# Position columns in two 32-row groups per head, and four-head chunks for the first group of the first batch

## The chip, the cores and the metric

The kernel runs as one program on all 8 cores of one Trainium2 chip. Each core computes two of the 16 batch rows by itself; the cores share nothing but the memory that the inputs come from. The metric is the device time of the slowest core in microseconds (us). PE is the matrix engine, DVE the vector engine, ACT the scalar engine, POOL the general engine, SP the engine that issues most DMAs. ACT, DVE and POOL work each through its own list of instructions strictly in order; so does PE with its matmuls.

## The reference

One layer of attention and one mixture-of-experts layer, each with a layernorm ahead of it and behind it (cut to what matters here):

```python
def attention(x, Wq, Wk, Wv, Wproj, q_rms_w, k_rms_w, omega, u):   # x: batch, 512 tokens, 128; 16 heads of 64
    q, k, v = ((x @ W).reshape(B, T, H, D) for W in (Wq, Wk, Wv))
    q, k = rmsnorm(q, q_rms_w), rmsnorm(k, k_rms_w)
    u_n = u / maximum(norm(u), 1e-6)
    gate = softplus(einsum('bthd,hd->bht', k, u_n) / sqrt(D))
    bias = -max(i - j, 0) * (softplus(omega) * slopes)[h] * gate[j]
    scores = einsum('bihd,bjhd->bhij', q, k) / sqrt(D) + where(i >= j, bias, -inf)
    return einsum('bhij,bjhd->bihd', softmax(scores), v).reshape(B, T, H * D) @ Wproj
x = x + layernorm(attention(layernorm(x), ...))
x = x + layernorm(moe(layernorm(x), ...))        # 16 experts, 4 kept, and a shared one
```

## The kernel before

A core has two batch rows, worked one behind the other and overlapped (t = 0 and 1 in the code). The 16 heads form 8 pairs; a pair is one **slot** (m = 0 to 7) of `iteration(t)`. The 512 tokens are four tiles of 128. Products of float32 inputs are made of three matmuls on a high and a low part (`split_product`, L935).

What a slot holds on PE: `first_units` (L972) forms the scores of the pair against key tiles 0 and 1, six pairs of 64-row matmuls for the two heads (`products`, L948) and then four 32-row matmuls that add the position bias (`positions`, L964); then come the products of probabilities with values of the pair of the slot before (`pv`, L995, 40 matmuls per head that the trace shows as 80 rows for a pair), the transposes of the next pair's queries and keys ("tq", "tk"), of finished outputs ("ty"), the scores against key tiles 3 and 2 (`third_unit`), and behind it pieces of other work. A piece is a row of the tables `PROLOGUE`, `FIRST_SLOTS` and `SECOND_SLOTS` (L24 to L46): "qk0" and "qk1" are the projections of keys (i = 0 to 3) and queries (i = 4 to 7) of one token tile for the first or second group of eight heads, "v0" and "v1" those of the values, "gl" the gate logits, "al" the transposes of a group's position columns. All engines walk the same tables, so a table row moves on every engine. Pieces share a ring of four PSUM banks in the order of the tables: a piece waits until the piece four rows ahead of it has been read out (`free_bank`, L927).

Around a "qk" piece stands this chain: PE projects; ACT squares the chunk (`square`, L757) and copies it (`evacuate_chunk`, L748); DVE sums the squares per head (`square_sums`, L1424); after four chunks DVE forms means (`mean_squares`), ACT takes logarithm and exponential (`roots`, L671), DVE corrects the root (`root_fixed`, L1369) and scales the pair's queries and keys (`scale_pair`, L1433, a 0.6 us instruction for each). After the transpose ACT makes the high part (`high_q`, `high_k`, L704, L713) and DVE the low part (`low_q`, `low_k`, L1411, L1418).

The position bias is a product of six bf16 columns per key (three parts of two numbers) with rows that depend on the query's position alone. `alibi_columns` (L1458) makes the columns on DVE in seven dependent steps from the gate, behind ACT's `softplus` (L725). They stand in `al`, 64 columns per token tile: head b of a pair in columns 32b to 32b+31. "al" turns them with eight transposes per group (L1051, L1052), twice, into rows 0 to 63 and again into rows 64 to 127, and ACT copies the result to `alT` (`alibi_turned`, L718). The rows `alQ` are made on POOL (`alibi_row_pattern`, L574); POOL also splits the later weights (`split_w1`, L593) and masks probabilities (`mask`, L579).

Ahead of slot 0 stands a prologue: layernorm of the first row, its transposes, all eight "qk0" chunks, the gate weights (sixteen matmuls of two columns, L923), "gl", four "v0" pieces, the first pair's transposes and "al". The first layernorm waits for the input.

## Time and profile before

| | before |
|---|---|
| median of 3 runs | 245.31 us (244.81 to 246.0) |
| the profiled execution | 245.05 us |
| its span on the slowest core, first to last instruction | 243.3 us |
| spans of the eight cores | 241.6 to 243.3 us |
| PE busy | 224.9 us (92% of the span) |
| PE weight loads busy | 186.9 us (77%) |
| DVE busy | 175.8 us (72%) |
| ACT busy | 144.2 us (59%) |
| POOL busy | 59.0 us (24%) |

All times of the trace are from the start of the span of the slowest core (core 7). Outside the span lie 245.05 - 243.3 = 1.75 us. Matmuls are pipelined: the duration of one is longer than the distance to the next, so distances between starts tell what a matmul costs. The profile lists a granted clock for PE: 1.00 is 2.4 GHz, 0.50 is 1.2 GHz.

### The profile page before, as it was taken

What the parts mean: (1) busy time and instruction counts of PE and PEld (TensorE: products, weight loads), DVE (VectorE), ACT (ScalarE), POOL (GpSimd) and SP (SyncE); (2) the same over time, 40 slices, a digit from 0 to 9 for tenths busy, and PEclk for the clock granted to TensorE, in tenths of its full rate; (3) what the DMA queues carried; (4) which work ended last, traced back from release to release, by engine and by line L of the source; (5) the groups of instructions that cost most, each with busy time, mean ns of one, the idle gap of its engine ahead of it and who ended that gap; (6) DMA issues with size and microseconds to landing.
All of it is one profiled execution on the core that took longest, in us unless ns stands there. A gap on an engine that the chain in (4) does not pass through costs nothing.

```text
span 243.3 us, 6708 instructions; the slowest of 8 cores (241.6 to 243.3 us)
## 1 busy us (share of the span) xinstructions
PE 224.9 (92%) x2691; PEld 186.9 (77%) x2691; DVE 175.8 (72%) x492; ACT 144.2 (59%) x312; POOL 59.0 (24%) x114
## 2 busy tenths in 40 slices
PE   0598899999999999899999999999999999999992
PEld 0387578878778788687898788877868888998892
DVE  2676868949876758877717894788597668579864
ACT  2496698886878879659817768746445131423220
POOL 2450392330221320203302322403032012100062
PEclk9997999999999999999999999999999999999999
DMA  5799001000000000000000000000000000000002
GB/s 130 205 302 274 7 1 46 3 0 3 4 0 3 4 1 3 0 5 0 3 0 3 1 3 3 4 0 3 3 0 3 4 0 0 3 0 0 4 5 82
DMA packets 5230, 6.76 MB, mean 28 GB/s; under 512 B 880, under 2 KB 3312, under 8 KB 5200
## 3 DMA queue, kind: packets, MB, share of 16 engines
q1 hardware_dynamic: 4992, 6.32, 9.2%
q8 instruction: 21, 0.34, 0.6%
q14 instruction: 9, 0.07, 0.1%
q10 hardware_dynamic: 208, 0.02, 0.1%
HBM read 5.82 MB, written 0.52 MB: 26 GB/s over the span
## 4 chain that ended last, share of the span: by engine, by line
PE 66%; DVE 16%; ACT 8%; issue 4%; POOL 3%; DMA 2%; POOLq 0%; ACTq 0%; DVEq 0%
PE ps_work L1012 15%; PE ps_scores L960 13%; PE ps_work L937 6%; PE ps_work L944 5%; PE ps_work L939 5%; PE ps_work L938 5%; PE ps_work L1153 3%; PE ps_work L1094 3%; PE ps_scores L969 3%; ACT probs L701 2%; PE ps_work L1020 2%; PE ps_scores L1162 2%; DMA xin<-in_x 2%; ACT sq L763 1%; DVE ssq L1428 1%
## 5 line engine op out<-in xcount | busy, mean ns | idle before, releaser
L589 POOL TENSOR_SCALAR_AFFINE_SELECT probs<-probs 128x384 f32<-128x384 f32 x64 | 31.8, 529 | 102.7 <-ACT probs L701 102.7
L701 ACT ACTIVATE probs<-ps_scores 128x384 f32<-128x384 f32 (+1 forms) x96 | 43.7, 535 | 21.2 <-PE ps_scores L969 21.1
L1012 PEld LDWEIGHTS ps_work<-v,probs 128*64 128x64 f32 x1280 | 38.7, 138 | 4.1 <-issue 3.0
L1012 PE MATMUL ps_work<-v,probs 128*64 128x66 f32 x1280 | 40.9, 223 | 0.6 <-DVE th L1606 0.5
L1428 DVE TENSOR_REDUCE ssq<-sq 128x8 f32<-128x512 f32 x32 | 21.5, 681 | 9.4 <-ACT sq L763 9.1
L960 PE MATMUL ps_scores<-q_lo,k_hi 64*128 64x256 f32 (+2 forms) x128 | 24.2, 372 | 0.2 <-ACT probs L701 0.2
L1441 DVE TENSOR_TENSOR qk<-qk,rms 128x512 f32<-128x512 f32 x32 | 23.5, 772 | 0.1
L937 PE MATMUL ps_work<-w_lo,xT_hi 128*128 128x512 f32 x48 | 22.1, 460 | 0.9 <-ACT xT_hi L796 0.9
L763 ACT ACTIVATE sq<-ps_work 128x512 f32<-128x512 f32 x32 | 19.9, 621 | 3.3 <-PE ps_work L939 1.9
L960 PE MATMUL ps_scores<-q_hi,k_hi 64*128 64x256 f32 (+2 forms) x128 | 20.9, 320 | 0.0
L960 PE MATMUL ps_scores<-q_hi,k_lo 64*128 64x256 f32 (+2 forms) x128 | 20.9, 321 | 0.0
L753 ACT ACTIVATE qk<-ps_work 128x512 f32<-128x512 f32 x32 | 20.1, 629 | 0.0
L938 PE MATMUL ps_work<-w_hi,xT_lo 128*128 128x512 f32 x48 | 20.0, 416 | 0.0
L939 PE MATMUL ps_work<-w_hi,xT_hi 128*128 128x512 f32 x48 | 19.9, 415 | 0.0
L960 PEld LDWEIGHTS ps_scores<-q_lo,k_hi 64*128 64x128 f32 x128 | 12.1, 184 | 8.6 <-issue 6.9
L944 PE MATMUL ps_work<-consts,qk 128*128 128x128 f32 x128 | 18.1, 283 | 0.6 <-DVE qk L1441 0.6
L1414 DVE SCALAR_TENSOR_TENSOR q_lo<-ps_work,wqk,q_hi 128x512 fp32r<-128x512 f32 x16 | 12.0, 748 | 8.5 <-ACT q_hi L711 8.4
L711 ACT ACTIVATE q_hi<-ps_work,wqk 128x512 fp32r<-128x512 f32 x16 | 11.1, 693 | 8.6 <-PE ps_work L944 8.6
L944 PEld LDWEIGHTS ps_work<-consts,qk 128*128 128x128 f32 x128 | 14.3, 144 | 2.2 <-issue 1.4
L1408 DVE TENSOR_TENSOR y_pair<-ps_work,rsum 128x256 f32<-128x256 f32 x32 | 13.6, 425 | 2.1
L937 PEld LDWEIGHTS ps_work<-w_lo,xT_hi 128*128 128x128 f32 x48 | 9.8, 205 | 4.1 <-issue 1.4
L960 PEld LDWEIGHTS ps_scores<-q_hi,k_hi 64*128 64x128 f32 x128 | 12.2, 184 | 0.7
(216 smaller groups left out, 460.4 us busy)
## 6 DMA issues: line engine op xcount, KB each, us to landing
hT<-in_gate_up_T SPq DMA_DIRECT2D x3, 256.0 KB, 7.2
dn<-in_down_T SPq DMA_DIRECT2D x1, 576.0 KB, 9.2
xin<-in_x SPq DMA_DIRECT2D x2, 256.0 KB, 3.3
hT<-in_Wk SPq DMA_DIRECT2D x2, 256.0 KB, 5.7
hT<-in_Wq SPq DMA_DIRECT2D x2, 256.0 KB, 6.0
hT<-in_Wv SPq DMA_DIRECT2D x2, 256.0 KB, 6.1
probs<-in_WkT SPq DMA_DIRECT2D x1, 512.0 KB, 5.9
wp<-in_Wproj SPq DMA_DIRECT2D x1, 512.0 KB, 9.3
```

Source lines behind the costliest of these rows:

```text
L589: last = pool.affine_select(out=v, in_=v, compare_op=ALU.is_ge, fill=0.0, base=0, pattern=[[0, len(cols)], [1, P]], channel_multiplier=-1)
L701: act.activation(pr[2 * (m % 2) + b][:, c0:c0 + n], ps_s[(3 * m + k) % 2][b][:, skipped:skipped + n], ACT.Exp).then_inc(exp_ready, 1)
L753: act.activation((k_tok if is_k(i) else q_tok)[:, tile_of(i), g * HG:(g + 1) * HG, 0:D], bank(t, kind, i)[:, :].rearrange("p (h d) -> p h ...
L763: act.activation(sq[i % 2][:, :], bank(t, kind, i)[:, :], ACT.Square).then_inc(sq_ready, 1)
L937: pe.matmul(dst, lhs_hi, rhs_lo, start=True, stop=False)
L938: pe.matmul(dst, lhs_lo, rhs_hi, start=False, stop=False)
L939: return pe.matmul(dst, lhs_hi, rhs_hi, start=False, stop=True)
L944: last = pe.transpose(dst[:, n * P:(n + 1) * P], tok[:, n, 2 * m:2 * m + 2, :].rearrange("p h d -> p (h d)"), ident[:, :])
L960: pe.matmul(ps_s[n_unit % 2][b][:, c:c + n], lhs[half_of(b), keys], rhs[half_of(b), queries], start=c == 0 and lhs is kh and rhs is ql, st ...
L1012: last = pe.matmul(y[rows_, i * P:i * P + VW], pr[h % 4][:, at:at + P // 2], vg[g][:, j, c:c + VW], start=(j == 0), stop=(j == i))
L1428: dve.tensor_reduce(ssq[:, 1 - is_k(i), tile_of(i), :], sq[i % 2][:, :].rearrange("p (h d) -> p h d", d=D), AX_X, ALU.add).then_inc(ssq_re ...
L1441: dve.tensor_tensor(tokens, tokens, rms[:, g, :, 1 - is_q, in_group].unsqueeze(3).to_broadcast([P, NT, 2, D]), ALU.mult).then_inc(q_scaled ...
```

## The change

1. **Layout of the position columns.** Head b of a pair now starts at column 64b of a token tile's 128 columns. Tiles lie 160 columns apart in `al`, and odd tiles are read 32 columns earlier, so that after one full transpose per tile the columns of even tiles stand in rows 0 to 31 (head 0) and 64 to 95 (head 1), those of odd tiles in rows 32 to 63 and 96 to 127, and zeros elsewhere. "al" is four transposes instead of eight. `first_units` uses the 32-row groups 64b (tile 0) and 64b+32 (tile 1). `third_unit` uses a head's whole 64 rows, the same rows as its products; the zeros add nothing.
2. **Value rows** are 65 columns per head instead of 66 (`VW`).
3. **Four-head chunks.** For the first group of the first batch row a "qk0" chunk is two token tiles by four heads: six matmuls of 256 columns instead of three of 512. Chunks 0 and 1 are keys, 2 and 3 queries of heads 0 to 3; chunks 4 to 7 the same for heads 4 to 7. The prologue has chunks 0 to 5 and "v0" 0; chunks 6 and 7 and "v0" 1 to 3 move into slot 0, behind the third unit. The pieces of the second group move back in the tables: slot 0 has five pieces behind its third unit instead of three, slots 1, 2 and 3 four instead of three.
4. **The rest.** Heads 4 to 7 get their own means, roots, gates, columns and turn ("ar" in slot 1, behind "qk1" 0) under new names `rest_...`. Slot 2 waits for their turned columns.
5. **Order in the prologue.** Both halves of the gate weights run behind chunk 3; "tk" of pair 0 stands ahead of "gl"; "al" of the first heads stands on PE behind the products of slot 0's first units; `tq` 0 on DVE between two steps of the columns.
6. **POOL and SP.** The load of the position rows is issued ahead of the second half of the weights; POOL splits k1 after the first columns are ready and does the other two splits and two row patterns behind the masks of slots 0 and 1.

ACT ahead of slot 0. Squares (`sq`) and copies (`qk`) of chunks with the first logarithm and exponential; before:

```order
L763 ACTIVATE sq<-ps_work 128x512
L753 ACTIVATE qk<-ps_work 128x512
L763 ACTIVATE sq<-ps_work 128x512
L753 ACTIVATE qk<-ps_work 128x512
L763 ACTIVATE sq<-ps_work 128x512
L753 ACTIVATE qk<-ps_work 128x512
L763 ACTIVATE sq<-ps_work 128x512
L753 ACTIVATE qk<-ps_work 128x512
L763 ACTIVATE sq<-ps_work 128x512
L753 ACTIVATE qk<-ps_work 128x512
L675 ACTIVATE ms_log<-msq 128x32
L677 ACTIVATE ms_inv<-ms_log 128x32
```

The same place with the change:

```order
L830 ACTIVATE sq<-ps_work 128x512
L816 ACTIVATE qk<-ps_work 128x2x256
L830 ACTIVATE sq<-ps_work 128x512
L816 ACTIVATE qk<-ps_work 128x2x256
L830 ACTIVATE sq<-ps_work 128x512
L711 ACTIVATE ms_log<-msq 128x4x4
L713 ACTIVATE ms_inv<-ms_log 128x4x4
L816 ACTIVATE qk<-ps_work 128x2x256
L830 ACTIVATE sq<-ps_work 128x512
L816 ACTIVATE qk<-ps_work 128x2x256
L711 ACTIVATE ms_log<-msq 128x4x4
L713 ACTIVATE ms_inv<-ms_log 128x4x4
```

The roots of the keys moved from behind the fifth chunk to behind the third square, and those of the queries, formerly behind all eight chunks and the first key transpose, to behind the fourth chunk.

PE in slot 1, from the positions of the third unit on (the rows with `w_lo` and `w_hi` are the pieces behind it); before:

```order
L969 MATMUL ps_scores<-alibi_queries,alibi_keys 128x256 x2
L937 MATMUL ps_work<-w_lo,xT_hi 128x512
L938 MATMUL ps_work<-w_hi,xT_lo 128x512
L939 MATMUL ps_work<-w_hi,xT_hi 128x512
L937 MATMUL ps_work<-w_lo,xT_hi 128x512
```

The same place with the change:

```order
L1047 MATMUL ps_scores<-alibi_queries,alibi_keys 128x256 x2
L1017 MATMUL ps_work<-w_lo,xT_hi 128x512
L1018 MATMUL ps_work<-w_hi,xT_lo 128x512
L1019 MATMUL ps_work<-w_hi,xT_hi 128x512
L1138 MATMUL ps_work<-ident_bf,alibi_tok 128x128 x4
L1017 MATMUL ps_work<-w_lo,xT_hi 128x512
```

The transposes of the rest's columns now stand between the first and the second of the slot's pieces, with three pieces behind them. DVE in the same slot, from the low parts of the pair; before:

```order
L1414 SCALAR_TENSOR_TENSOR q_lo<-ps_work,wqk,q_hi 128x512
L1421 TENSOR_TENSOR k_lo<-ps_work,k_hi 128x512
L1441 TENSOR_TENSOR qk<-qk,rms 128x4x128 x2
L1428 TENSOR_REDUCE ssq<-sq 128x8
L1367 TENSOR_SCALAR msq<-ssq 128x32
```

and with the change:

```order
L1535 SCALAR_TENSOR_TENSOR q_lo<-ps_work,wqk,q_hi 128x512
L1542 TENSOR_TENSOR k_lo<-ps_work,k_hi 128x512
L1640 SCALAR_TENSOR_TENSOR gz<-gz,gsp 128x4x4
L1642 TENSOR_TENSOR w_gate<-gz,w_alibi 128x4x4
L1645 TENSOR_TENSOR w_gate<-w_gate,consts 128x4x4
L1648 CAST alibi_tok<-w_gate 128x4x2x2 x2
L1653 TENSOR_TENSOR alibi_rest<-w_gate,alibi_tok 128x4x4 x2
L1656 CAST alibi_tok<-alibi_rest 128x4x2x2 x2
L1659 TENSOR_TENSOR alibi_tok<-alibi_rest,alibi_tok 128x4x2x2 x2
L1575 TENSOR_TENSOR qk<-qk,rms 128x4x128 x2
L1554 TENSOR_REDUCE ssq<-sq 128x8 x4
L1468 TENSOR_SCALAR msq<-ssq 128x32
```

The seven steps of the rest's columns moved in between the pair's low keys and the scaling of a later pair, and four sums of squares stand in a row behind them. In slot 2 ACT has, from the copy of the turned outputs (`yT`) to the roots of the queries, two chunks before and four with the change; before:

```order
L739 ACTIVATE yT<-ps_work 128x512
L763 ACTIVATE sq<-ps_work 128x512
L753 ACTIVATE qk<-ps_work 128x512
L763 ACTIVATE sq<-ps_work 128x512
L753 ACTIVATE qk<-ps_work 128x512
L675 ACTIVATE ms_log<-msq 128x32
```

and with the change:

```order
L799 ACTIVATE yT<-ps_work 128x512
L830 ACTIVATE sq<-ps_work 128x512
L820 ACTIVATE qk<-ps_work 128x512
L830 ACTIVATE sq<-ps_work 128x512
L820 ACTIVATE qk<-ps_work 128x512
L830 ACTIVATE sq<-ps_work 128x512
L820 ACTIVATE qk<-ps_work 128x512
L830 ACTIVATE sq<-ps_work 128x512
L820 ACTIVATE qk<-ps_work 128x512
L711 ACTIVATE ms_log<-msq 128x32
```

The logarithm, on which the scaling of pair 4 and slot 3 wait, moved two chunks back. The core of the diff:

```diff
-PROLOGUE = [("xT", 0)] + [("qk0", i) for i in range(8)] + [("gl", 0), ("tk", 0), ("v0", 0), ("v0", 1), ("tq", 0)]
-PROLOGUE += [("v0", 2), ("v0", 3), ("al", 0)]
+PROLOGUE = [("xT", 0), ("qk0", 0), ("qk0", 1), ("qk0", 2), ("qk0", 3), ("tk", 0), ("gl", 0), ("qk0", 4), ("tq", 0)]
+PROLOGUE += [("qk0", 5), ("v0", 0), ("al", 0)]
 FIRST_SLOTS = [
-    [("tq", 1), ("tk", 1), ("qk1", 0), ("qk1", 1), ("qk1", 2)],
-    [("tq", 2), ("tk", 2), ("qk1", 3), ("qk1", 4), ("qk1", 5)],
-    [("tq", 3), ("tk", 3), ("ty", 0), ("qk1", 6), ("qk1", 7), ("v1", 0)],
-    [("tq", 4), ("tk", 4), ("ty", 1), ("v1", 1), ("v1", 2), ("v1", 3), ("al", 1)],
+    [("tq", 1), ("tk", 1), ("qk0", 6, -1), ("qk0", 7, -1), ("v0", 1, -1), ("v0", 2, -1), ("v0", 3, -1)],
+    [("tq", 2), ("tk", 2), ("qk1", 0), ("ar", 0), ("qk1", 1), ("qk1", 2), ("qk1", 3)],
+    [("tq", 3), ("tk", 3), ("ty", 0), ("qk1", 4), ("qk1", 5), ("qk1", 6), ("qk1", 7)],
+    [("tq", 4), ("tk", 4), ("ty", 1), ("v1", 0), ("v1", 1), ("v1", 2), ("v1", 3), ("al", 1)],
...
-    VW = D + 2
+    VW = D + 1
...
-        al = sb("alibi_tok", [P, NT, 2 * AL * PAIRS // 2], BF16)
+        GROUP = AL * PAIRS // 2
+        AL_STEP = P + GROUP
+        al = sb("alibi_tok", [P, NT * AL_STEP - GROUP], BF16)
...
+                products(t, m, 1)
+                if t == 0 and m == 0:
+                    piece(-1, "al", 0)
                 if m % 4 == 0:
                     pe.wait_ge(alT_ready, nth(t, 0, 2, m // 4))
+                if t == 0 and m == 2:
+                    pe.wait_ge(rest_alT_ready, 1)
...
-                        positions(t, m, k, k, UNITS[k][0], b).then_inc(scores_ready, 1)
+                        at = b * D + k * GROUP
+                        positions(t, m, k, UNITS[k][0], b, slice(at, at + GROUP)).then_inc(scores_ready, 1)
...
-                        last = positions(t, m, 2, 0, j, b)
+                        last = positions(t, m, 2, j, b, half_of(b))
...
-                        last = pe.transpose(w.bitcast(BF16)[0:P // 2, n * P:(n + 1) * P], al[:, n, :], ident_b[:, :])
-                        last = pe.transpose(w.bitcast(BF16)[P // 2:P, n * P:(n + 1) * P], al[:, n, :], ident_b[:, :])
+                        at = n * AL_STEP - n % 2 * GROUP
+                        last = pe.transpose(w.bitcast(BF16)[:, n * P:(n + 1) * P], al[:, at:at + P], ident_b[:, :])
...
+                    if t == -1:
+                        half, is_q, n = first_chunk(i)
...
+                        for k in range(2):
+                            tokens = slice((n.start + k) * P, (n.start + k + 1) * P)
+                            last = split_product(w[:, k * BANK // 2:(k + 1) * BANK // 2], xT_hi[:, tokens], xT_lo[:, tokens],
+                                                 w_hi[:, w0:w0 + BANK // 2], w_lo[:, w0:w0 + BANK // 2])
...
+            def rest_roots():
+
+                act.wait_ge(rest_msq_ready, 2)
+                act.activation(rest_log, rest_msq, ACT.Ln).then_inc(rest_act_step, 1)
+                act.wait_ge(rest_act_step, 1)
+                act.activation(rest_inv, rest_log, ACT.Exp, scale=-0.5).then_inc(rest_inv_ready, 1)
...
+                            if t == 0 and m == 1:
+                                alibi_columns(-1, 1, 0, rest=True)
...
-                for n, (k, g) in enumerate(W_CHUNKS[FAST_CHUNKS:]):
-                    if n == EARLY_SPLITS:
-                        pool.wait_ge(rows_in, 16)
-                        alibi_row_pattern(0)
-                        pool.wait_ge(alibi_ready, 1)
-                        for m in range(1, PAIRS // 2):
-                            alibi_row_pattern(m)
-                    split_w1(n, k, g)
+                split_w1(0, "v", 0)
+                pool.wait_ge(rows_in, 16)
+                alibi_row_pattern(0)
+                pool.wait_ge(alibi_ready, 1)
+                split_w1(1, "k", 1)
+                alibi_row_pattern(1)
```

## Rows read from the trace of the kernel before

**Rows 1.** Busy time in slot 1: stretch, its length, busy us (instructions), PE clock, DMA.

```profile
34.90:43.80 8.90, 8.84 (x132) 6.98 (x131) 8.03 (x15) 7.21 (x16) 4.14 (x8) 1.00 0.11 31
```

**Rows 2.** Timeline of ACT, prologue: start, us, engine, line, operation, count [idle before].

```profile
14.58 0.60 ACT L763 ACTIVATE sq<-ps_work 128x512 f32<-128x512 f32 x1 [0.19 <-PE ps_work L939]
...
17.63 0.23 ACT L675 ACTIVATE ms_log<-msq 128x32 f32<-128x32 f32 x1
...
26.56 0.69 ACT L711 ACTIVATE q_hi<-ps_work,wqk 128x512 fp32r<-128x512 f32 x1 [0.59 <-PE ps_work L944]
...
28.45 0.59 ACT L723 ACTIVATE alibi_keys<-ps_work 128x512 bf16<-128x512 bf16 x1
```

**Rows 3.** Timeline of DVE, prologue, from the scaled queries to the low queries.

```profile
25.06 0.69 DVE L1441 TENSOR_TENSOR qk<-qk,rms 128x512 f32<-128x512 f32 x1
25.67 0.18 DVE L1482 SCALAR_TENSOR_TENSOR gz<-gz,gsp 128x32 f32<-128x32 f32 x1
...
27.68 0.74 DVE L1414 SCALAR_TENSOR_TENSOR q_lo<-ps_work,wqk,q_hi 128x512 fp32r<-128x512 f32 x1
```

**Rows 4.** Timeline of PE, prologue and the first scores of slot 0.

```profile
20.83 1.35 PE L1083 MATMUL ps_work<-wg,xT 128*128 128x16 f32 x8 [0.94 <-DVE wg L1362]
...
28.48 0.50 PE L960 MATMUL ps_scores<-q_lo,k_hi 64*128 64x512 f32 x2
...
29.90 0.39 PE L969 MATMUL ps_scores<-alibi_queries,alibi_keys 32*128 32x512 bf16 x4
```

**Rows 5.** Busy time by stretch on core 7, columns as in Rows 1.

```profile
21.40:24.70 3.30, 3.30 (x14) 2.91 (x14) 1.28 (x6) 1.46 (x7) 0.00 (x0) 0.50 0.80 275
```

**Rows 6.** The same on core 4.

```profile
23.40:26.80 3.40, 3.18 (x10) 2.23 (x9) 3.09 (x16) 2.17 (x6) 0.00 (x0) 0.50 0.01 2
```

**Rows 7.** Timeline of PE, slot 1: third unit, then three pieces.

```profile
40.34 0.39 PE L960 MATMUL ps_scores<-q_lo,k_hi 64*128 64x256 f32 x2
...
41.50 0.50 PE L937 MATMUL ps_work<-w_lo,xT_hi 128*128 128x512 f32 x1
...
42.30 0.40 PE L937 MATMUL ps_work<-w_lo,xT_hi 128*128 128x512 f32 x1
...
43.00 0.40 PE L937 MATMUL ps_work<-w_lo,xT_hi 128*128 128x512 f32 x1
```

**Rows 8.** Timeline of DVE: behind the low keys of slot 1; first column step of slot 3.

```profile
42.00 1.60 DVE L1441 TENSOR_TENSOR qk<-qk,rms 128x512 f32<-128x512 f32 x2
...
60.03 0.18 DVE L1482 SCALAR_TENSOR_TENSOR gz<-gz,gsp 128x32 f32<-128x32 f32 x1
```

**Rows 9.** Timeline of POOL, slot 3: the masks.

```profile
60.79 1.65 POOL L589 TENSOR_SCALAR_AFFINE_SELECT probs<-probs 128x384 f32<-128x384 f32 x4 [7.98 <-ACT probs L701]
```

**Rows 10.** Timeline of PE, slot 3 and the start of slot 4.

```profile
54.69 2.55 PE L1012 MATMUL ps_work<-v,probs 128*64 128x66 f32 x80
57.23 1.23 PE L944 MATMUL ps_work<-consts,qk 128*128 128x128 f32 x8
...
62.94 0.22 PE L1051 MATMUL ps_work<-ident_bf,alibi_tok 128*64 128x128 bf16 x1 [0.44 <-DVE alibi_tok L1499]
...
63.28 0.50 PE L960 MATMUL ps_scores<-q_lo,k_hi 64*128 64x512 f32 x2
```

**Rows 11.** Timeline of ACT, slot 2: the two squares of the slot.

```profile
52.66 0.59 ACT L763 ACTIVATE sq<-ps_work 128x512 f32<-128x512 f32 x1
...
53.62 0.61 ACT L763 ACTIVATE sq<-ps_work 128x512 f32<-128x512 f32 x1
```

**Rows 12.** Timeline of PE, end of the third unit of slot 1.

```profile
40.91 0.28 PE L960 MATMUL ps_scores<-q_hi,k_lo 64*128 64x256 f32 x2
41.02 0.28 PE L960 MATMUL ps_scores<-q_hi,k_hi 64*128 64x256 f32 x2
41.23 0.34 PE L969 MATMUL ps_scores<-alibi_queries,alibi_keys 32*128 32x128 bf16 x4
```

**Rows 13.** Timeline of the weight loads at the same place.

```profile
41.23 0.11 PEld L969 LDWEIGHTS ps_scores<-alibi_queries,alibi_keys 32*128 32x128 bf16 x4
```

More of the change, by code:

```diff
@@ L101, in offset @@
         return 1
-    if t == 0 and kind in ("ty", "pv"):
+    if t == 0 and kind in ("ty", "pv", "ar"):
         return 0
@@ L109, in v_on_scalar, with first_chunk @@
 def v_on_scalar(t, kind, i):
-    return t != 0 or kind == "v1" and i > 0
+    return t == 1 or t == 0 and kind == "v1" and i > 0 or t == -1 and i >= FIRST_V_ON_SCALAR
+def first_chunk(i):
+    half, rest = divmod(i, 4)
+    is_q, n = divmod(rest, 2)
+    return half, is_q, slice(2 * n, 2 * n + 2)
 def nth(t, off, per, i):
@@ L818, in prologue @@
                 omega_softplus()
[L819 to L825 removed]
+                piece(-1, "xT", 0)
+                piece(-1, "qk0", 0)
+                piece(-1, "qk0", 1)
+                square(-1, 1, "qk0", 2)
+                roots(-1, 1, 0, 0)
+                evacuate_chunk(-1, "qk0", 2)
+                piece(-1, "qk0", 3)
+                roots(-1, 1, 0, 1)
+                piece(-1, "tk", 0)
+                softplus(-1, 1, 0)
+                piece(-1, "qk0", 4)
+                piece(-1, "tq", 0)
+                piece(-1, "qk0", 5)
+                piece(-1, "al", 0)
             def iteration(t):
@@ L962, in products, with positions @@
                     c += n
[L964 to L967 removed]
+            def positions(t, m, k, j, b, rows_):
                 end = sum(max(WIDTH[i], MIN_COLS) for i in UNITS[k][:UNITS[k].index(j) + 1])
@@ L1689, in iteration @@
                     late_scale = any(is_q and g == pair // (PAIRS // 2) for g, is_q in done_in(t, m))
-                    for kind, i in others(t, m):
-                        piece(t, kind, i)
+                    for at, kind, i in others(t, m):
+                        piece(at, kind, i)
+                        if (at, kind, i) == (-1, "qk0", 7):
+                            rest_mean_squares()
                         if kind == "tk":
+                            if t == 0 and m == 1:
+                                alibi_columns(-1, 1, 0, rest=True)
                             if t == 0 and m == 3:
@@ L1696, in iteration @@
                                 alibi_columns(t, 1, 0)
-                            if t + after < B and not late_scale:
+                            if t + after < B and not late_scale and (t, m) != (0, 0):
                                 scale_pair(t, after, pair, 1)
```

305 lines of the change are left out of this document (207 added, 98 removed).

## The prediction

> **What bounds the kernel now.** I read the busy shares first, then the busy time slot by slot, then the timelines of PE, ACT and DVE side by side where the change moves work. The reader is to see in the stretches that PE has hardly a gap once the first scores run: 8.84 of 8.90 us in slot 1 [rows 1]. From the first positions at 29.90 [rows 4] on, work for PE is therefore time, and what is moved out of the prologue comes back in full unless PE waits where it lands. In the prologue it is the other way round: PE starts late, runs for one stretch at half clock (0.50, that is 1.2 GHz, at 21.4 to 24.7 us [rows 5]), and the first scores wait for a chain ACT, DVE, PE, ACT, DVE: the roots of the queries come after eight chunks, scaling at 25.06, high part at 26.56, low part at 27.68, products at 28.48 [rows 2 to 4]. So the question is how much earlier this chain ends, and how much of that the slots pay back.
>
> The sum is made against the profiled execution, 245.05 us, of which 243.3 is the span of core 7. It lies 0.26 under the median of the three runs.
>
> **The head start.** The squares keep their place: the third is at 14.58 [rows 2] with either kind of chunk, since six matmuls of 256 columns are as many columns as three of 512. What follows at once now is the logarithm of the keys, about 15.1 instead of 17.63 [rows 2]. With logarithm and exponential 0.5, the third sum in front on DVE, root 0.6 and scaling 0.69 (a duration as in [rows 3]) the first keys are scaled near 17.1. The queries follow: fourth sum and mean to 18.0, and DVE then waits for "gl", which PE reaches behind the gate weights and the key transposes at about 17.7; with 0.9 to 1.35 us for "gl" (its 1.35 lay half in the slow stretch [rows 4, 5]) the root of the queries ends near 19.5 and scaling starts at 19.6 instead of 25.06 [rows 3]. The high part starts 1.5 after that (25.06 to 26.56 [rows 2, 3]), the low part 0.75 after the high one, products 0.8 after the low one (27.68 to 28.48 [rows 3, 4]): 22.65 instead of 28.48, 5.8 us earlier.
>
> The positions do not gain all of it. Before, ACT's copy of the turned columns (28.45, 0.59 us [rows 2]) lay under the products. Now PE turns the columns behind the products: 22.65 + 1.42 (28.48 to 29.90 [rows 4]) = 24.1, then 0.3 for four transposes, 0.3 of hand-over and 0.59 of copy: positions at 25.3 instead of 29.90. That is 4.6. It assumes full clock. PE's work from 15.3 to 18.6 (two-column and 16-column matmuls, four transposes) is of the sort that stood ahead of the slow stretch before, so I count one such stretch here too: 0.45 on "gl" and some 0.15 on the query transposes lie on the chain. I take **4.0**; bounds 4.6 (none) and 2.4 (it lasts over chunk 5, "v0" and the products, 0.70 + 0.70 + 1.42 us of PE doubled, less what waits there anyway; core 4 had a slow stretch to 26.8 [rows 6]).
>
> **What the slots pay back.** A projection piece costs PE 0.70 (42.30 to 43.00 [rows 7]).
> - Slot 0 has five pieces behind the third unit instead of three: 1.4. ACT and DVE keep up there: ACT has two chunks and two copies instead of three chunks.
> - Slots 1, 2 and 3 have one piece more each: 2.1. The extra turn "ar" costs about 0.3 (the eight of slot 3 took 0.34, 62.94 to 63.28 [rows 10]).
> - **A wait of PE in slot 1.** The columns of the rest are made on DVE behind the low keys. These end 1.66 after PE's transposes (40.34 to 42.00 [rows 7, 8]). The seven steps then took 2.0 until DVE was free again in the prologue (25.67 to 27.68 [rows 3]), about 2.3 until PE could turn, and 2.9 in slot 3 (60.03 to 62.94 [rows 8, 10]), where POOL's masks run beside them [rows 9], as they will here; half as many heads take perhaps 0.2 off. PE needs only the third unit and one piece to get there, 1.16 + 0.80 (40.34 to 42.30 [rows 7]), 1.86 with the saving below. The wait is 1.66 + 2.3 to 2.9 - 0.2 to 0 - 1.86 = 1.9 to 2.7; I take 2.3. Three pieces stand behind it on PE, and slot 2 behind them.
> - **A wait in slot 3.** Pair 4 is scaled after the last square of slot 2: square at 53.62 [rows 11], transposes at 57.23 [rows 10], 3.61 later, just when PE came from "pv". With four chunks in slot 2 ACT makes that square two chunks later, 2 x 0.96 (52.66 to 53.62 [rows 11]) = 1.9, and PE comes 0.70 later: a wait of 1.2. The wait for the columns of the second group there (0.44 [rows 10]) has one more piece in front and shrinks to 0.1: -0.35.
>
> Together 1.4 + 2.1 + 0.3 + 2.3 + 1.2 - 0.35 = 6.95.
>
> On SP one load goes ahead of three others; the first of those (k1) is wanted on PE only in slot 1. On POOL the splits and patterns move behind the masks of slots 0 and 1, and what waits for them (a piece or a position one to two slots later) has several us of cover; if that went, the price would be a split's 1.9 us. Both I count at nothing.
>
> **What the tiles save.** In a third unit pairs of products start 0.11 apart (40.91, 41.02), but the 32-row positions start 0.21 after the last pair, at 41.23 [rows 12]. With the same 64 rows as the products they can start at the next step: 0.10 for each of 16 third units, 1.6. Lower bound 0, if the change from float32 to bf16 alone costs the same pause, which no row separates; the nearest row, 41.23, speaks for the tile. By the Trainium skill, "TensorEngine Tiling (Array Packing)", section Tiling Modes, changing the tiling mode drains the engine, while changing the tile alone does not; the trace agrees with a pause of 0.10. Another page speaks against the change: by "TensorE: Matmul & The Clock Gate", Part 3, weights load beside a running matmul only into other row groups, so loads into the rows that the products still use would have to wait. The trace differs: the four loads for 32-row positions start within 0.11 us [rows 13], though the second pair loads into the rows that the first pair is using. By the page the saving would be gone and about 0.1 more lost per unit.
>
> The value columns: a pair's "pv" takes 2.54 (54.69 to 57.23 [rows 10]); 65/66 of it saves 0.04, times 16 = 0.6 if the columns set the pace, nothing if the weight loads do. I take 0.3. Three remaining turns of columns with four transposes instead of eight: 0.1 each of 0.34, 0.3 (0 to 0.5). The 32-row positions in the first units change rows but not tile size: nothing.
>
> By the Trainium skill, "SBUF — State Buffer", section Who interferes with whom, a DVE instruction with two inputs in SBUF and a GpSimd instruction that reads it block each other. The trace agrees: seven steps took 2.9 beside masks and 2.3 without. By that page the wait in slot 1 would be at its upper end, 2.7, and the sum 0.4 higher.
>
> **How the numbers follow.** 6.95 - 4.0 - 1.6 - 0.3 - 0.3 = +0.75, so 245.05 + 0.75 = **245.8 us**, within 0.5% (1.2 us, about what a measurement of this kernel can tell from no change). With the small bounds (wait 1.9 to 2.7, "pv", turns, head start 3.5 to 4.6) this case lies between 244.6 and 246.8.
>
> Rivals:
> - *The slow clock lasts* (slower). Place: PE from 18 to 25 us. It decides when half clock still holds at the first products (22.65). Head start 2.4 instead of 4.0: 247.4. For it speaks that PE's work is thinner there than before and core 4's stretch [rows 6]; the slowest of eight cores counts. Chance 0.15.
> - *The third units save nothing*, since the pause is that of the type: 247.4. Chance 0.08.
> - *Loads wait for their rows*, the page's rule: 245.8 + 1.6 + 1.6 = 249.0. The rows speak against it. Chance 0.03.
> - *The waits are covered* (faster). The clock stays full (4.6), the columns are ready at the lower bound (1.9), savings are at their upper ends (1.65, 0.6, 0.5), and ACT uses PE's wait in slot 1 to work ahead, so that the wait in slot 3 is 0.5: 245.05 + 5.85 - 7.35 = 243.6. Against it: ACT's squares in slot 2 begin behind PE's third unit, whenever that comes. Chance 0.19.
>
> The forecast has the rest, 0.55; 0.46 of that lies within 0.5% and 0.09 above. Faster by over 0.5%: 0.19; same: 0.46; slower: 0.09 + 0.15 + 0.08 + 0.03 = 0.35. A range from 243.6 to 248.2 leaves out half of the fast case, the page's rule and the ends where several bounds meet, less than 2 in 10.
>
> **What would show it.** First positions near 25.3 to 26 us (step one); "ar" on PE with an idle time near 2.3 released by DVE; slot 2 starting about where it did (43.8); the query transposes of slot 3 waiting about 1.2 for a scaling; positions of third units 0.11 behind the last products instead of 0.21; "pv" at 2.50 to 2.54. Wrong would make it: "ar" without a wait, an ACT that isn't late in slot 2, or a PE that waits in slot 0, which I count as full.

## The result and the profile after

The changed kernel takes 252.13 us (median of 4 runs, 251.92 to 253.9) against 245.06 beside it: 1.030 times as long, with a 95% interval of 1.026 to 1.033. The forecast was 245.8, the range ended at 248.2. The profiled execution took 252.11 us, its span on the slowest core, now core 3, is 250.4.

The loss lies in five slots. Slots are measured from one first score to the next, in the changed kernel on core 3, before on core 7, each among the slowest of its execution. The columns of these two groups are the stretch, its length, PE's busy time (with its instructions), the granted clock, the DMA share and GB/s. After:

```profile
8.00:24.78 16.78, 14.71 (x77) 0.80 0.92 262
24.78:33.65 8.87, 8.04 (x67) 1.00 0.04 14
33.65:47.30 13.65, 11.03 (x137) 0.90 0.08 21
47.30:57.42 10.12, 10.12 (x137) 0.97 0.01 2
57.42:70.75 13.33, 10.48 (x141) 1.00 0.01 2
70.75:80.73 9.98, 9.60 (x139) 1.00 0.01 2
```

Before, slots 0 to 4:

```profile
28.48:34.93 6.45, 6.30 (x49) 1.00 0.02 4
34.93:43.79 8.86, 8.79 (x130) 1.00 0.11 31
43.79:52.95 9.16, 9.16 (x136) 1.00 0.01 2
52.95:63.28 10.33, 9.89 (x142) 1.00 0.01 2
63.28:72.89 9.61, 9.61 (x141) 1.00 0.01 2
```

The reader is to see two things. PE, which had hardly a gap before, stands still in slot 1 (13.65 long, 11.03 busy) and in slot 3 (13.33, 10.48). And the clock is below 1.00 in the prologue, slot 1 and slot 2. Against the prediction, step by step (the predicted sum of each slot is made from the terms of the text ahead):

| | predicted | measured |
|---|---|---|
| first scores | -5.2 | 24.78 - 28.48 = -3.70 |
| slot 0 | +2.5 | 8.87 - 6.45 = +2.42 |
| slot 1 | +3.2 | 13.65 - 8.86 = +4.79 |
| slot 2 | +0.6 | 10.12 - 9.16 = +0.96 |
| slot 3 | +1.3 | 13.33 - 10.33 = +3.00 |
| slot 4 | -0.1 | 9.98 - 9.61 = +0.37 |
| the rest | -1.5 | (250.4 - 80.73) - (243.3 - 72.89) = -0.74 |
| together | +0.8 | +7.10 |

**Prologue.** PE's timeline on core 3; the rows answer to [rows 4]. They are the sixteen matmuls of the gate weights, the key transposes, the gate logits, the query transposes, chunk 5, the first scores and the first positions:

```profile
15.04 1.84 PE L1003 MATMUL ps_scores<-probs 128*128 128x2 f32 x16
17.32 1.09 PE L1024 MATMUL ps_work<-consts,qk 128*128 128x128 f32 x4 [0.44 <-DVE qk L1575]
18.20 1.73 PE L1180 MATMUL ps_work<-wg,xT 128*128 128x16 f32 x8
...
21.70 1.09 PE L1024 MATMUL ps_work<-consts,qk 128*128 128x128 f32 x4 [0.30 <-DVE qk L1575]
22.44 0.56 PE L1017 MATMUL ps_work<-w_lo,xT_hi 128*128 128x256 f32 x1
...
24.78 0.51 PE L1040 MATMUL ps_scores<-q_lo,k_hi 64*128 64x512 f32 x2
...
27.28 0.39 PE L1047 MATMUL ps_scores<-alibi_queries,alibi_keys 32*128 32x512 bf16 x4 [0.69 <-ACT alibi_keys L766]
```

The clock there (columns as above):

```profile
17.00:19.00 2.00, 1.68 (x9) 0.57 0.92 284
19.00:21.00 2.00, 2.00 (x11) 0.50 1.05 201
21.00:23.00 2.00, 1.70 (x8) 0.50 1.03 229
```

From 17 us to beyond 23 PE runs at half clock (1.2 GHz), where before it was one stretch of 3.3 us [rows 5]. Between 22.44 and 24.78 PE has no gap: chunk 5 and "v0" 0, 1.40 us at full clock, take 2.34. The first scores wait for these and not for the low queries, which DVE has ready at 24.37 (23.62 + 0.75). DVE's scaling of the queries and the low queries on core 3:

```profile
20.86 0.69 DVE L1575 TENSOR_TENSOR qk<-qk,rms 128x512 f32<-128x512 f32 x1
...
23.62 0.75 DVE L1535 SCALAR_TENSOR_TENSOR q_lo<-ps_work,wqk,q_hi 128x512 fp32r<-128x512 f32 x1 [0.65 <-ACT q_hi L754]
```

All eight cores fall to half clock between 17 and 20 us, and the first positions come at 25.4 to 27.8, by how long it lasts and by when the core's first projection starts (9.57 to 10.72).

**Slot 1.** PE on core 3, behind the third unit:

```profile
40.06 0.28 PE L1040 MATMUL ps_scores<-q_hi,k_hi 64*128 64x256 f32 x2
40.19 0.34 PE L1047 MATMUL ps_scores<-alibi_queries,alibi_keys 64*128 64x128 bf16 x4
40.46 0.50 PE L1017 MATMUL ps_work<-w_lo,xT_hi 128*128 128x512 f32 x1
...
43.64 0.38 PE L1138 MATMUL ps_work<-ident_bf,alibi_tok 128*128 128x128 bf16 x4 [2.22 <-DVE alibi_tok L1659]
...
44.61 0.63 PE L1017 MATMUL ps_work<-w_lo,xT_hi 128*128 128x512 f32 x1
```

The wait at "ar" is 2.22, predicted 2.3. What was not predicted stands behind it: projections take 0.63 a matmul instead of 0.40, since the clock fell to half behind the wait (columns as above):

```profile
46.00:48.00 2.00, 2.00 (x8) 0.50 0.00 0
```

That happened on cores 0, 2, 3 and 4; slot 1 takes 13.5 to 14.0 us there and 12.45 on the other four. The positions of the third unit start 0.13 behind the last products (40.06, 40.19), before 0.21 [rows 12]. On DVE the columns of the rest ran beside POOL's masks:

```profile
41.03 0.17 DVE L1640 SCALAR_TENSOR_TENSOR gz<-gz,gsp 128x16 f32<-128x16 f32 x1
41.23 0.44 DVE L1642 TENSOR_TENSOR w_gate<-gz,w_alibi 128x16 f32<-128x16 f32 x1
...
43.17 0.32 DVE L1659 TENSOR_TENSOR alibi_tok<-alibi_rest,alibi_tok 128x16 bf16<-128x16 f32 x2
```

**Slot 3.** PE on core 3, from the transposes of pair 4 to the turn of the columns:

```profile
62.92 1.23 PE L1024 MATMUL ps_work<-consts,qk 128*128 128x128 f32 x8 [1.20 <-DVE qk L1575]
...
68.39 0.40 PE L1019 MATMUL ps_work<-w_hi,xT_hi 128*128 128x512 f32 x1
70.43 0.40 PE L1138 MATMUL ps_work<-ident_bf,alibi_tok 128*128 128x128 bf16 x4 [1.64 <-DVE v L1813]
```

DVE at the same time:

```profile
68.21 0.45 DVE L1659 TENSOR_TENSOR alibi_tok<-alibi_rest,alibi_tok 128x32 bf16<-128x32 f32 x2
68.48 1.29 DVE L1575 TENSOR_TENSOR qk<-qk,rms 128x512 f32<-128x512 f32 x2
69.69 0.68 DVE L1813 COPY v<-ps_work 128x512 f32<-128x512 f32 x1
```

And ACT, the copies of the other values and of the turned columns:

```profile
70.46 1.58 ACT L859 ACTIVATE v<-ps_work 128x512 f32<-128x512 f32 x3 [3.27 <-DVE v L1813]
71.92 0.61 ACT L766 ACTIVATE alibi_keys<-ps_work 128x512 bf16<-128x512 bf16 x1
```

The wait for the scaling of pair 4 is 1.20, as predicted. The wait at "al" (0.44 before [rows 10], predicted 0.1) is 1.64, and its releaser is not the columns, which were there at 68.66. It is DVE's copy of "v1" 0: four value pieces now stand in slot 3, so "al" is the fourth piece behind "v1" 0 and needs its PSUM bank, and DVE reads that out only behind the columns and the scaling of pair 5. ACT's three value copies wait in turn for this one, and the copy of the turned columns behind them, so that the first positions of slot 4 wait too (0.34). On cores 0 and 2 the clock falls to half behind the wait at "al" as well: slot 4 takes 11.1 us there and 10.0 on the other six.

### The profile page after: what moved, and what is told of

It reads as the page before. It is cut to its first block, busy times and chain, and to the rows that moved or that the text cites. A ratio compares the mean times of both kernels' runs of the same rounds, so it can differ in the third digit from the quotient of the medians.

```text
span 250.4 us, 6766 instructions; the slowest of 8 cores (248.4 to 250.4 us)
## 1 busy us (share of the span) xinstructions
PE 226.3 (90%) x2703; PEld 190.4 (76%) x2703; DVE 181.3 (72%) x513; ACT 144.9 (58%) x316; POOL 57.4 (23%) x114
## 4 chain that ended last, share of the span: by engine, by line
PE 61%; DVE 19%; ACT 9%; issue 5%; POOL 3%; DMA 2%; POOLq 0%; ACTq 0%; DVEq 0%
PE ps_work L1095 13%; PE ps_scores L1040 10%; PE ps_work L1017 6%; PE ps_work L1024 5%; PE ps_work L1019 5%; PE ps_work L1018 5%; PE ps_work L1253 3%; PE ps_work L1191 3%; PE ps_scores L1047 2%; DVE qk L1575 2%; ACT probs L744 2%; DMA xin<-in_x 2%; PE ps_scores L1262 2%; PE ps_work L1103 1%; ACT sq L830 1%
## 5 line engine op out<-in xcount | busy, mean ns | idle before, releaser
L744 ACT ACTIVATE probs<-ps_scores 128x384 f32<-128x384 f32 (+1 forms) x96 | 43.6, 533 | 18.7 <-PE ps_scores L1047 18.7
L622 POOL TENSOR_SCALAR_AFFINE_SELECT probs<-probs 128x384 f32<-128x384 f32 x64 | 29.9, 499 | 106.9 <-ACT probs L744 106.9
L1095 PE MATMUL ps_work<-v,probs 128*64 128x65 f32 x1280 | 40.8, 223 | 1.0 <-DVE th L1766 0.6
L1017 PE MATMUL ps_work<-w_lo,xT_hi 128*128 128x512 f32 (+1 forms) x56 | 23.9, 427 | 1.0 <-ACT xT_hi L865 0.9
L1554 DVE TENSOR_REDUCE ssq<-sq 128x8 f32<-128x512 f32 x24 | 16.1, 681 | 8.0 <-ACT sq L830 8.0
L1019 PE MATMUL ps_work<-w_hi,xT_hi 128*128 128x512 f32 (+1 forms) x56 | 21.9, 391 | 0.0
L1018 PE MATMUL ps_work<-w_hi,xT_lo 128*128 128x512 f32 (+1 forms) x56 | 21.9, 391 | 0.0
L820 ACT ACTIVATE qk<-ps_work 128x512 f32<-128x512 f32 x24 | 15.0, 627 | 0.0
L1017 PEld LDWEIGHTS ps_work<-w_lo,xT_hi 128*128 128x128 f32 x56 | 12.1, 216 | 3.9 <-issue 1.5
L1019 PEld LDWEIGHTS ps_work<-w_hi,xT_hi 128*128 128x128 f32 x56 | 12.1, 215 | 1.9
```

The lines of the kernel that those rows point to most:

```text
L622: last = pool.affine_select(out=v, in_=v, compare_op=ALU.is_ge, fill=0.0, base=0, pattern=[[0, len(cols)], [1, P]], channel_multiplier=-1)
L744: act.activation(pr[2 * (m % 2) + b][:, c0:c0 + n], ps_s[(3 * m + k) % 2][b][:, skipped:skipped + n], ACT.Exp).then_inc(exp_ready, 1)
L820: act.activation((k_tok if is_k(i) else q_tok)[:, tile_of(i), g * HG:(g + 1) * HG, 0:D], bank(t, kind, i)[:, :].rearrange("p (h d) -> p h ...
L1017: pe.matmul(dst, lhs_hi, rhs_lo, start=True, stop=False)
L1018: pe.matmul(dst, lhs_lo, rhs_hi, start=False, stop=False)
L1019: return pe.matmul(dst, lhs_hi, rhs_hi, start=False, stop=True)
```

## The experiments

**1. Tiles alone, 65 columns alone.** Both are the kernel before with a part of the change. The first run has the new layout, the 64-row positions, the four transposes and the 65 columns, the second only this:

```diff
-    VW = D + 2
+    VW = D + 1
```

> The kernel before with the new layout of the position columns, third-unit positions on 64-row tiles, one full transpose per token tile, and value rows of 65 columns; eight-head chunks and all tables as before. If the saving of the third unit is the tile's (positions start 0.12 us behind the last products instead of 0.21, and each slot from 5 on is about 0.09 shorter, as in the changed kernel), the time falls by 16 x 0.09 = 1.4 and by up to 0.1 for each of four turns: 243.3 to 243.7 against 245.06. If that shortening belonged to the four-head chunks or to the value columns, this run is equal to the one with 65 columns alone.

> The kernel before with value rows of 65 instead of 66 columns and nothing else. If weight loads set the pace of the products with the values, nothing changes: 244.9 to 245.2, and a pair of heads still takes 2.54 to 2.55 us. If the columns set the pace, 16 x 0.04 = 0.6 less: 244.4.

With 65 columns: 245.05 against 245.05, ratio 1.0004 (0.9990 to 1.0019). Nothing, as expected where loads set the pace. With the tiles: 244.25, ratio 0.9970 (0.9954 to 0.9987). 0.8 us faster, half of what I expected. Slots 2 and 5 to 10 are each 0.06 to 0.11 shorter, so the saving of the third unit is the tile's. But slot 3 is 0.15 longer. PE's timeline of the tiles alone on core 0 at its end:

```profile
61.69 0.38 PE L1053 MATMUL ps_work<-ident_bf,alibi_tok 128*128 128x128 bf16 x4 [0.71 <-DVE alibi_tok L1500]
62.01 0.50 PE L962 MATMUL ps_scores<-q_lo,k_hi 64*128 64x512 f32 x2
```

PE comes earlier and waits longer for the columns (0.71 instead of 0.44 [rows 10]). The columns themselves take longer too, 2.93 from their first step to their end instead of 2.76: POOL's masks, now earlier in the slot, run beside the first cast, which takes 0.71 for its two instructions instead of 0.33. The four full transposes take 0.32 to the next scores (61.69 to 62.01), the eight took 0.34: the 0.1 that I gave each turn isn't there.

**2. The wait at "al".** The changed kernel with "v1" 0 read out by ACT (a wait of ACT that belongs to its first value copy moves along and is not shown):

```diff
-    return t == 1 or t == 0 and kind == "v1" and i > 0 or t == -1 and i >= FIRST_V_ON_SCALAR
+    return t == 1 or t == 0 and kind == "v1" or t == -1 and i >= FIRST_V_ON_SCALAR
```

> The changed kernel with the first value piece of the second group (slot 3) read out by ACT instead of DVE. If the turn at the end of slot 3 waits for its ring bank, which holds that piece until DVE has made the columns and scaled pair 5, the wait of 1.64 falls to 0.1 or less and slot 4 loses its 0.4: 250.1 against 252.13. If the turn waits for the columns themselves (seven steps beside POOL's masks), the wait stays above 1 and the time at 252.

249.88, ratio to the kernel before 1.0205 (1.0182 to 1.0227): 2.25 less. Slot 3 takes 11.7 instead of 13.3 on all cores, slot 4 9.50 instead of 9.98; on core 7 PE reaches the turn behind its last projection with no wait listed:

```profile
67.91 0.40 PE L1019 MATMUL ps_work<-w_hi,xT_hi 128*128 128x512 f32 x1
68.33 0.38 PE L1138 MATMUL ps_work<-ident_bf,alibi_tok 128*128 128x128 bf16 x4
```

So the wait at "al" came from the ring bank, not from the columns.

**3. The wait at "ar", moved to the end of slot 1.**

```diff
-    [("tq", 2), ("tk", 2), ("qk1", 0), ("ar", 0), ("qk1", 1), ("qk1", 2), ("qk1", 3)],
+    [("tq", 2), ("tk", 2), ("qk1", 0), ("qk1", 1), ("qk1", 2), ("qk1", 3), ("ar", 0)],
```

> The changed kernel with the turn of the rest's columns as the last piece of slot 1, behind all four projections, instead of behind the first. If the 2.2 us wait and the half clock behind it on cores 0, 2, 3 and 4 come from PE standing still there, the wait shrinks to about 0.3 (three pieces of 0.70 run meanwhile), the first positions of slot 2 wait up to 0.7 for ACT's copy, no half clock follows, and the slowest core ends 2.2 to 2.9 earlier: 249.2 to 250.0 against 252.13. If instead the rest's columns bound slot 2 wherever they are turned, the wait reappears whole at the positions of slot 2 and the time stays within 0.5 of 252.1.

252.74, ratio 1.0323 (1.0292 to 1.0353): nothing gained. The wait came back at the positions of slot 2, as the rival had it, and the time is 0.6 above 252.13. PE on core 0:

```profile
48.00 0.39 PE L1047 MATMUL ps_scores<-alibi_queries,alibi_keys 32*128 32x512 bf16 x4 [2.51 <-ACT alibi_keys L792]
```

ACT, the third square of the slot and the copy of the turned columns:

```profile
45.39 0.60 ACT L830 ACTIVATE sq<-ps_work 128x512 f32<-128x512 f32 x1 [1.83 <-DVE ssq L1554]
...
47.32 0.63 ACT L792 ACTIVATE alibi_keys<-ps_work 128x512 bf16<-128x512 bf16 x1
```

The wait is 2.51 at the positions of slot 2 instead of 2.22 at "ar". There are two buffers for squares; DVE, busy with columns and scaling until 44.6, does not sum them, so ACT's third square waits 1.83, and the copy of the turned columns stands behind it. Slot 1 takes 10.3 on all cores, but the clock now falls behind the new wait, on six cores, where slot 2 takes 13.8 to 14.0 (12.4 on the other two). Moving the turn on PE only moves the wait; the next experiment changes DVE's order.

**4. The columns of the rest at the head of slot 1 on DVE.** ACT's softplus for them moves ahead too, to between the exponentials of the first and the second score unit (not shown):

```diff
                 for m in range(PAIRS):
+                    if t == 0 and m == 1:
+                        alibi_columns(-1, 1, 0, rest=True)
                     for kind, h in pvs(t, m):
                         normalise_head(t, offset(t, kind, h), h)
...
-                            if t == 0 and m == 1:
-                                alibi_columns(-1, 1, 0, rest=True)
```

> The changed kernel with the columns of heads 4 to 7 made on DVE at the head of slot 1, ahead of normalising pair 0 and of the low queries and keys of pair 2 (ACT's softplus moves between the exponentials of the first and the second score unit). If PE waits for the rest's turn only because DVE starts the columns behind the low keys and runs them beside the masks, the wait of 2.2 falls to 0.3 or less, PE no longer falls to half clock behind it, slot 1 takes 9.8 to 10.3 instead of 12.45 to 14.0 and the time is 249.0 to 249.9 against 252.13. If DVE as a whole is full in slot 1, the low queries, sums or scalings are late instead, PE waits for a ring bank or in slot 2, and the time stays above 251.

249.50, ratio 1.0180 (1.0166 to 1.0193): 2.6 less. Slot 1 takes 10.1 on all eight cores, and no core falls to half clock in it. DVE on core 1, with no mask of POOL beside it:

```profile
38.24 0.17 DVE L1642 TENSOR_TENSOR w_gate<-gz,w_alibi 128x16 f32<-128x16 f32 x1
...
39.62 0.33 DVE L1659 TENSOR_TENSOR alibi_tok<-alibi_rest,alibi_tok 128x16 bf16<-128x16 f32 x2
```

From the second step to the end of the last they take 1.7 (38.24 to 39.95) instead of 2.3 (41.23 to 43.49), and the second step 0.17 instead of 0.44, the mask beside it being the difference. The Trainium skill, "SBUF — State Buffer", section Who interferes with whom, has a DVE instruction with two SBUF inputs and a GpSimd instruction that reads SBUF block each other; these rows agree. Part is given back: the turn of pair 0's outputs in slot 2 waits 0.76. Its ring bank holds the first "pv" of pair 1 (four rows ahead of it), and DVE reads that out late, behind gate logits and layernorm statistics.

**5. Both repairs,** those of experiments 2 and 4 together.

> The changed kernel with both single repairs: the first value piece of the second group read out by ACT, and the columns of heads 4 to 7 made at the head of slot 1. If the two waits are independent, the savings add: 252.13 - 2.25 - 2.63 = 247.2 (246.9 to 247.6). If the later wait is only the earlier one passed on (or slot 3 is bound by something else that comes up then), the sum is not reached: 248.2 or more.

248.12, ratio 1.0123 (1.0105 to 1.0140). 4.0 less, not 4.9, so they add only in part. On cores without half clock in these slots the first repair gives 1.63 in slot 3 and 0.48 in slot 4, less 0.33 at the very end of the program that I did not follow up, and the second 2.35 in slot 1 less 0.64 in slot 2: together 3.5. That the single runs gained more because the slowest core got rid of a half clock as well is argued, not shown.

**6. The clock in the prologue.** Three runs of the changed kernel. In the first, chunk 4 stands between the two halves of the gate weights on PE. In the second, DVE besides scales the queries ahead of the gate logits. The third is the first with seven matmuls behind the gate logits whose result nobody reads; its edit:

```diff
-PROLOGUE = [("xT", 0), ("qk0", 0), ("qk0", 1), ("qk0", 2), ("qk0", 3), ("tk", 0), ("gl", 0), ("qk0", 4), ("tq", 0)]
+PROLOGUE = [("xT", 0), ("qk0", 0), ("qk0", 1), ("qk0", 2), ("qk0", 3), ("qk0", 4), ("tk", 0), ("gl", 0), ("tq", 0)]
...
+            def fill(n):
+
+                for _ in range(n):
+                    pe.matmul(ps_s[1][1][:, :], xT_hi[:, 0:P], w_hi[:, 0:BANK], start=True, stop=True)
...
                     piece(-1, kind, i)
+                    if kind == "gl":
+                        fill(7)
...
-                    if (kind, i) == ("qk0", 3):
-                        gate_weights(0)
-                        gate_weights(1)
+                    if (kind, i) in (("qk0", 3), ("qk0", 4)):
+                        gate_weights(i - 3)
```

> The changed kernel with chunk 4 between the two halves of the gate weights on PE (eight two-column matmuls, chunk, eight), so that the sixteen no longer stand together. If the half clock of the prologue (17 to 24 us on all eight cores) follows this stretch of thin work, it starts later or is shorter, and the first positions come about 1 us earlier (near 25.5 to 26.3 on the slowest core): 250.8 to 251.4 against 252.13. If the half clock comes from PE's waits in the prologue, it stays, and the time is within 0.5 of 252.1.

> As the run with the halves apart, and DVE corrects the root of the queries and scales them ahead of the gate logits, not behind. If the first scores wait for the chain over the gate logits and the scaled queries, scaling starts near 19.3 instead of 20.9 and the first positions come another 1 us earlier: 249.7 to 250.5. If PE's own row of pieces at half clock (chunk 5 and the first values ahead of the scores) sets the start, this run is within 0.4 of the one with the halves apart.

> The run with the halves of the gate weights apart, and seven matmuls of 512 columns whose result is never read, on PE behind the gate logits, where PE waits 1.76 for the scaled queries. If that wait is what the half clock of the prologue follows (it began there on all eight cores), the clock stays at 1.00 up to the first scores, chunk 5 and the first values take 0.70 each, and the first positions come at 24.8 to 25.5 instead of 26.4 to 27.9: 249.6 to 250.6 against 251.94. If the half clock follows the thin matmuls before it, nothing changes or the filling itself delays the queries: 251.9 or more.

Apart alone: 251.94, ratio 1.0283 (1.0266 to 1.0300), no gain. The half clock now starts after 18 us on all cores, on five of them after 20, but it lies on chunk 5, the values and the scores instead. On these five it starts in or behind PE's wait for the scaled queries (1.76 to 1.77 on every core). On cores 0, 3 and 7 it starts ahead of that wait or with it, on core 3 at 18.7 in the middle of the gate logits, without a wait of PE since the projections. PE on core 4:

```profile
20.31 0.63 PE L1024 MATMUL ps_work<-consts,qk 128*128 128x128 f32 x4 [1.76 <-DVE qk L1574]
...
23.33 0.79 PE L1040 MATMUL ps_scores<-q_lo,k_hi 64*128 64x512 f32 x2
```

Its clock (stretch, length, PE busy, clock, DMA share, GB/s):

```profile
20.00:22.00 2.00, 1.69 (x11) 0.79 1.01 232
22.00:24.00 2.00, 2.00 (x8) 0.50 0.90 354
```

With the wait of 1.76 filled, the clock of core 4 stays up:

```profile
20.00:22.00 2.00, 1.95 (x14) 1.00 1.01 311
22.00:24.00 2.00, 1.85 (x16) 1.00 0.39 135
```

On six of eight cores there is no half clock before the first positions, and these come at 24.5 to 26.1. Cores 2 and 3 still fall, at 19.1, just where the gate logits end and the filling begins; the seven matmuls take 3.33 there instead of 1.87 and hold up the query transposes, and the first positions come at 27.1 to 27.2. So the expectation for the prologue came true on six cores, though its premise, that the half clock began in the wait on all eight, does not hold. The time does not agree: 252.06, ratio 1.0275 (1.0245 to 1.0305), as the slowest core counts, and seven cores instead of four now fall to half clock behind the wait at "ar" in slot 1 (13.8 to 14.0). With the queries first the time is 253.52 (ratio 1.0358, 1.0334 to 1.0383), worse than either theory: the queries are scaled earlier, but ACT then copies chunk 4 later, behind the softplus, and chunk 5 waits 1.08 for that bank.

**7. Everything mended.** Gate weights apart and filled, the rest's columns early, the columns of the second group in slot 2 (experiment 8), and one projection moved ahead, so that slot 3 has three value pieces again. Of the edit only the tables are shown, of which each row is cut at its front:

```diff
-    [..., ("v0", 3, -1)],
-    [..., ("qk1", 0), ("ar", 0), ("qk1", 1), ("qk1", 2), ("qk1", 3)],
-    [..., ("qk1", 4), ("qk1", 5), ("qk1", 6), ("qk1", 7)],
-    [..., ("v1", 0), ("v1", 1), ("v1", 2), ("v1", 3), ("al", 1)],
+    [..., ("v0", 3, -1), ("qk1", 0)],
+    [..., ("qk1", 1), ("ar", 0), ("qk1", 2), ("qk1", 3), ("qk1", 4)],
+    [..., ("qk1", 5), ("qk1", 6), ("qk1", 7), ("v1", 0)],
+    [..., ("v1", 1), ("v1", 2), ("v1", 3), ("al", 1)],
```

> The changed kernel with every repair: gate weights apart and filled, the rest's columns at the head of slot 1, the columns of the second group in slot 2, and one projection moved from slot 1 to slot 0, so that slot 2 has three and the first value piece and slot 3 three value pieces, as before. If the four waits and the clock were all that was lost, the time is 242.5 to 243.5, as good as tiles and early columns without the four-head chunks (242.84). If the work moved out of the prologue (five projections, 3.5, and the two turns with their copy, 1.3) weighs as much as the head start, the time is 244.0 to 245.5, slower than without four-head chunks.

247.14 (ten runs, 245.2 to 250.1), ratio 1.0073 (1.0051 to 1.0095), 1.6 above the upper end that I gave. PE's waits from 18 to 80 us on core 7, which kept full clock (who waited for whom, us in total, how often, the longest):

```profile
PE ps_work L1026 <- DVE qk L1583: 1.0, 1, 1.0
PE ps_work L1019 <- DVE y_pair L1537: 0.8, 1, 0.8
PE ps_scores L1049 <- ACT alibi_keys L766: 0.7, 1, 0.7
```

Here the first scores come at 22.53, 6.0 earlier than before, and slots 0 to 4 take 50.8 instead of 44.4: 6.4 paid back, 2.5 of it in waits. The first of the three is pair 4's scaling; the second, in slot 1, is the ring bank of the first "pv", which DVE reads out behind the rest's columns. In a run of 246.96 the cores with a mean clock of 0.998 or more end at 242.2 to 243.8, those with 0.991 at 245.1 and 245.2, so there the scatter goes with the clock. The slowest run (250.1, the profiled one) has more to it: its slowest core, 0, began its first projection at 12.10 instead of 9.40 to 10.54 and then fell to half clock besides. Why it began late stays open.

**8. Tiles without four-head chunks, columns of the second group early.** The tiles alone, with these columns made on DVE in slot 2 instead of slot 3 (and ACT's softplus for them ahead of it, not shown); a second run fills PE's prologue with five unread matmuls around the gate logits.

```diff
-                            if t == 0 and m == 3:
+                            if t == 0 and m == 2:
                                 alibi_columns(t, 0, 1)
```

> The run with the tiles alone (244.25; PE waits 0.71 at the end of slot 3 for the columns of the second group, 0.44 before) with these columns made in slot 2, where DVE stands idle for 2.4 us, instead of in slot 3. If the third units' saving in slot 3 only ran into DVE's chain beside the masks, the wait goes and slot 3 is 0.7 shorter: 243.4 to 243.8. If the sums of squares of slot 2 are late in exchange, the turned queries of slot 3 wait about 0.7 and the time stays at 244.2.

> The run with tiles and early columns (eight-head chunks), and three matmuls of 512 columns that nobody reads ahead of the gate logits, two behind them. If the half clock at 21 to 24.7 us follows PE's wait for the gate weights (0.7 to 0.9), the clock stays at 1.00 and the first positions come up to 1 us earlier: 241.9 to 242.5 against 242.84. If it follows the thin matmuls of the gate logits themselves, the time stays within 0.3 of 242.84 or grows by the filling.

242.84, ratio 0.9913 (0.9899 to 0.9928): 2.2 less than before, the best of all, and 0.6 below the lower end that I gave. Slot 3 takes 9.36 instead of 10.48 with the tiles alone and 10.33 before, and the turn runs without a wait listed:

```profile
61.72 0.40 PE L1055 MATMUL ps_work<-ident_bf,alibi_tok 128*128 128x128 bf16 x4
62.04 0.51 PE L964 MATMUL ps_scores<-q_lo,k_hi 64*128 64x512 f32 x2
```

Filled: 243.00, ratio 0.9922 (0.9905 to 0.9940), no difference. No core falls to half clock in its prologue any more, yet the first positions stay at 28.8 to 30.6 (28.2 to 30.0 unfilled): with eight-head chunks, what the filling gave back in clock it cost in time.

## Why the prediction was wrong

The change cost 7.1 us on the span and not 0.75. By the table, the 6.35 between are 1.5 of head start, 1.6 in slot 1, 1.7 in slot 3, 0.8 in slots 2 and 4 and 0.75 of savings behind them.

- **Head start: the size was wrong.** The steps on ACT and DVE up to the gate logits came as worked out or earlier (third square 14.63, first keys scaled from 16.49, the queries' mean at 17.89). What failed is "I count one such stretch here too: 0.45 on 'gl' and some 0.15 on the query transposes". On core 3 the half clock covered the key transposes, the whole of the gate logits (1.73), the query transposes, chunk 5 and the values: first scores 3.7 earlier instead of 5.2. Of the 1.5 between, 0.8 lie ahead of the scaling of the queries (20.86, where 19.6 + 0.45 = 20.05 was forecast; the core's first projection also starts 0.35 later than core 7's before), 0.3 between the scaling and the high part (22.82), and 0.4 at the scores, which wait for chunk 5 and the values. The rival "the slow clock lasts" gave 2.4 for the positions, measured 29.90 - 27.28 = 2.6, but its number is partly luck: it had the doubled time on chunk 5, "v0" and the products, and on core 3 the products ran at full clock again (0.40 each from 25.11 on), while the loss stood further ahead. I put 0.15 on it although PE's work had become thinner there and the slowest of eight cores counts. Filling the wait ahead of the queries kept the clock on six cores (24.5 to 26.1, forecast 25.3), so there the chain was right and the clock was not.
- **Slot 0: right in its sum** (2.4 for 2.5). But "ACT and DVE keep up there" failed at its end: ACT copies the last values of the first group from 34.68 to 35.76, behind DVE's copy of one ahead of them, and the first "pv" of slot 1 stands still for 0.40 until 35.87.
- **Slot 1: the wait was right** (2.22 for 2.3), and so was its place on DVE. Missed is what follows: 1.0 to 1.6 of half clock on four cores. I had priced waits as their length only. Made early on DVE, the columns cost slot 1 neither the wait nor the half clock (10.1 on all cores).
- **Slot 2:** 0.4 more than forecast; on core 7, at full clock, 0.29 of the slot's growth is the turn of pair 0, which stands until DVE has read out the first "pv" of pair 1 from its ring bank; on core 3 the slot begins in slot 1's half clock.
- **Slot 3: one wait right, one wrong.** The scaling of pair 4 waited 1.20, as forecast. The term that failed is "the wait for the columns of the second group ... shrinks to 0.1: -0.35". It looked at the columns and not at the ring, though I had written that a piece waits for the piece four rows ahead: with a fourth value piece in the slot that is "v1" 0, read out by DVE last. It became 1.64, and the fast read-out took 2.25 off the time. I had no rival for this. Slot 4, forecast 0.1 shorter, is 0.4 longer for the same reason: with the fast read-out it takes 9.50 instead of 9.98.
- **The faster rival** did not come: both waits stood in full, 2.22 and 1.20.
- **Savings: half.** The 64-row tile saves 0.09 per third unit, 0.10 forecast; in the whole the tiles alone gave 0.8, since slot 3 gives it back to DVE. "pv" 0 instead of 0.3, the turns 0.02 each instead of 0.1. By the Trainium skill, "TensorEngine Tiling (Array Packing)", section Tiling Modes, only a change of mode drains the engine; the traces agree with 0.08 to 0.09 a unit, and the type is not it, as the positions are bf16 behind float32 products before and after. The rival after the Trainium skill's page "TensorE: Matmul & The Clock Gate", Part 3, that weight loads wait for their rows, did not come: positions start 0.13 behind products that use the same rows.

## What to carry to other kernels

When pieces move in a list that shares a ring of buffers, write down for each moved row which row now stands a ring's length ahead and which engine empties it, and in what order; the wait for data may be the smaller one. Here that happened in slot 3, and in small again in slots 1 and 2 of the repaired kernels. Work moved out of a prologue where PE idles into slots where PE is full comes back whole, so it pays only if the prologue gets shorter by more than that and its clock holds. Ask of a new wait on PE not only how long it is but whether the clock falls behind it, and take the slowest core.
